# Low-part one-hots for four columns at once, and 55 scatter columns moved from the sort into attention

**Profiler page.** The page is one execution under the profiler, slowest core; times in us unless marked ns, Lnnn a source line. Parts: engine busy times, 40 slices in busy tenths (PEclk is TensorE's granted clock), DMA queues, the critical chain, the costliest instruction groups (busy, mean ns, idle before and its releaser), DMA issues. The chain is left out here.

```text
span 6529.9 us, 97132 instructions
## 1 busy us (share of the span) xinstructions
PE 4404.4 (67%) x18795; PEld 2961.2 (45%) x18795; DVE 3644.6 (56%) x7986; ACT 2029.4 (31%) x6928; POOL 3674.9 (56%) x3568
## 2 busy tenths in 40 slices
PE   5799955888888765991556665675565556417990
PEld 2455524666655554660344444354443344315660
DVE  8799975888888864335444444323444444530005
ACT  2488842777777750220000000130000000002221
POOL 0677776777777732673777777205777776020004
PEclk8999977898899976995776667787678767658995
DMA  3000004444544464114333333203333334333113
GB/s 106 1 1 1 1 27 111 121 120 121 120 120 120 119 83 137 52 40 152 102 102 103 102 103 102 38 23 92 102 102 103 103 103 83 106 124 99 53 59 124
DMA packets 451146, 567.92 MB, mean 87 GB/s; under 512 B 199029, under 2 KB 346613, under 8 KB 450829
## 3 DMA queue, kind: packets, MB, share of 16 engines
q0 software_dynamic: 154144, 359.82, 21.6%
q1 hardware_dynamic: 245889, 155.79, 8.6%
q10 hardware_dynamic: 51052, 51.61, 2.3%
HBM read 474.21 MB, written 99.17 MB: 88 GB/s over the span
## 5 line engine op out<-in xcount | busy, mean ns | idle before, releaser
L933 POOL DMA_INDIRECT conv_sent<-t_x,conv_few x1664 | 1624.8, 976 | 656.5 <-issue 465.4
L1690 PE MATMUL conv_sum<-conv_sent,conv_oh 128*128 128x256 f32 x3328 | 1261.8, 545 | 1033.5 <-DMA conv_sent<-t_x,conv_few 682.7
L1690 PEld LDWEIGHTS conv_sum<-conv_sent,conv_oh 128*128 128x128 f32 x3328 | 863.7, 272 | 1431.1 <-DVE acc_conv L1709 972.8
L1709 DVE TENSOR_TENSOR acc_conv<-acc_conv,conv_sum 128x256 f32 x1664 | 701.2, 421 | 1188.8 <-PE conv_sum L1690 823.8
L1021 POOL DMA_INDIRECT attend_rows<-t_h,attend_few x880 | 923.8, 1050 | 343.8 <-issue 268.7
L1121 ACT ACTIVATE attend_wr<-attend_rows,attend_wr 128x64 f32<-128x64 f32 x3520 | 863.3, 333 | 3.6
L947 ACT COPY conv_few<-idx_d 128x4 int32 (+1 forms) x416 | 80.5, 193 | 2079.0 <-DMA conv_sent<-t_x,conv_few 2079.0
L293 POOL DMA_INDIRECT slots_dst<-sort_few x481 | 599.5, 1246 | 164.8 <-issue 135.3
L1081 PE MATMUL attend_ps_sum<-attend_wr,attend_oh 128*128 128x260 f32 x1760 | 555.1, 446 | 103.2 <-DVE acc_heads L1227 103.1
L654 PE MATMUL sort_acc<-sort_masks,sort_l 128*128 128x440 f16 x3128 | 614.1, 348 | 5.2
L1152 DVE TENSOR_REDUCE attend_pmax<-attend_ps_max 128x4 f32<-128x1024 f32 x440 | 536.7, 1220 | 5.8 <-PE attend_ps_max L1058 3.6
(11 more groups left out here) (480 smaller groups left out, 6205.5 us busy)
## 6 DMA issues: line engine op xcount, KB each, us to landing
attend_line<-locals SPq DMA_DIRECT2D x110, 256.0 KB, 3.5
conv_sent<-t_x,conv_few POOLq DMA_INDIRECT x1664, 2.8
experts_w<-in_L_ffn_w_dram SPq DMA_DIRECT2D x16, 1024.0 KB, 10.1
attend_rows<-t_h,attend_few POOLq DMA_INDIRECT x880
slots_in<-zeros SPq DMA_DIRECT2D x1, 8192.0 KB
experts_x<-slots_in SPq DMA_DIRECT2D x8, 1024.0 KB, 6.0
slots_dst<-sort_few POOLq DMA_INDIRECT x481
slots_out<-experts_y POOLq DMA_DIRECT2D x8, 896.0 KB, 10.5
```

The costliest lines, as they stand in the source:

```text
L933: pool.indirect_dma_start(out=ring[:, QUAD * h + k, :], out_offset=None, in_=table[:, :], in_offset=bass.IndirectOffsetOnAxis(ap=few[:, h, ...
L1690: pe.matmul(ps_sum[:, QUAD * (k % 2) + m, 0:D], oh[:, QUAD * k + m, :], sent[:, QUAD * k + m, :], start=True, stop=True).then_inc(scattere ...
L1709: dve.tensor_tensor(here, here, ps_sum[:, QUAD * (k % 2) + m, 0:D], ALU.add).then_inc(added, 1)
```

**Starting point.**

| what | value |
|---|---|
| median of 3 runs | 6514.9 us (6514.89 to 6519.64) |
| the profiled execution's own time | 6531.54 us |
| its span in the profile | 6529.9 us |
| PE busy | 4404.4 us (67%) |
| DVE busy | 3644.6 us (56%) |
| POOL busy | 3674.9 us (56%) |
| ACT busy | 2029.4 us (31%) |

**Reference program.**

```python
x = x + _L0_gnn_ref(_layernorm(x, axis=-1), jnp.stack([src, dst]), W, a_l, a_r)
# in it
h = (x @ W).reshape(n, 4, 64)
e = leaky_relu(hl[row] + hr[col], 0.2)          # row = src, col = dst
ee = exp(e - segment_max(e, row)[row])
out_h = segment_sum((ee / segment_sum(ee, row)[row]) * h[col], row)
...
x = x + _L0_ffn_ref(_layernorm(x)[None], ...)    # experts
x = x + _L1_gnn_ref(_layernorm(x), edge_index, ...)  # graph convolution: sums over dst
x = x + _L1_ffn_ref(_layernorm(x)[None], ...)    # routed experts
```

**Patch.** The low one-hots of four columns are made by one comparison instead of four. Its first operand is a table in which every value 0 to 127 stands four times in a row, its second the four low parts, repeated 128 times; the result has the four columns innermost, so ACT reads each column with a stride of four elements. ACT waits once for four columns. The table and the float16 low parts lie in memory of the sort that is free by then. The sort scatters 440 columns (40 batches of 11) instead of 481 (37 of 13), `project_heads` 49 instead of 63 (7 instead of 9 for each of seven groups), and attention 55: behind every second group of gathers POOL issues one scatter, whose three index values for each partition ACT has copied out before.

```diff
@@ -39,10 +39,10 @@
 BOTH = (TILES + 1) // 2
 MIDDLE = 14
 LOW_BITS, ONE, SECOND = 11, 4, 4096
-MIDST = 9
-EACH = 13
-FIRST = (EC - LATER * BATCH - MIDST * GROUPS) // EACH
-assert FIRST * EACH + MIDST * GROUPS + LATER * BATCH == EC
+MIDST, WITHIN = 7, 55
+EACH = 11
+FIRST = (EC - LATER * BATCH - WITHIN - MIDST * GROUPS) // EACH
+assert FIRST * EACH + MIDST * GROUPS + WITHIN + LATER * BATCH == EC
 HEADS, HD = 4, 64
 ZROW = NP - 1
 LOW = -1.0e38
@@ -226,7 +226,9 @@
         off = sb("off", [P, 2 * BOTH], F32)
         col_i, col_f, endc = sb("col_i", [TILES, 2], I32), sb("col_f", [TILES, 1], F32), sb("endc", [TILES, 1], F32)
         ge = sb("ge", [TILES, TD], F32)
-        lo1 = sb("lo1", [EP, U, P], F16)
+        plo16 = turn_lo[:, :].bitcast(F16)[:, 0:EC + QUAD]
+        each4 = turn_at[:, :].bitcast(F16)[:, 0:P * QUAD].rearrange("p (v q) -> p v q", q=QUAD)
+        lo1 = sb("lo1", [EP, U // QUAD, P, QUAD], F16)
         l12 = sb("l12", [EP, U, 2, P], F16)
         dlo, dhi = sb("dlo", [EP, U, P], F16), sb("dhi", [EP, U, TILES], F16)
         few = sb("few", [EP, 4, B, 3], I32)
@@ -440,8 +442,8 @@
             dve.wait_ge(shifted[t], 2 * TILES + 10)
             step(dve.tensor_tensor(halves(tmp_i[:, :]), halves(key[:, :]), accs[1][0:EP, :, 0:HC], ALU.add))
             step(dve.tensor_scalar(key[:, :], tmp_i[:, :], 127, None, ALU.bitwise_and))
-            lo, at = (plo, ptile) if t == "src" else (turn_lo, turn_at)
-            step(dve.tensor_copy(lo[:, :], key[:, :]))
+            lo, at = (plo16[:, 0:EC], ptile) if t == "src" else (turn_lo[:, :], turn_at)
+            step(dve.tensor_copy(lo, key[:, :]))
             step(dve.tensor_scalar(key[:, :], tmp_i[:, :], 7, None, ALU.arith_shift_right))
             step(dve.tensor_copy(at[:, :], key[:, :]))
             if t == "dst":
@@ -471,15 +473,17 @@
             dve_rank(dve, "src", MIDDLE, BOTH - 1)
             dve_offsets(dve, "src", c.buc_s)
             dve_positions(dve, "src")
-
+            dve.tensor_copy(each4[:, :, :], c.iota16[0:EP, 0:P].unsqueeze(2).broadcast_to([EP, P, QUAD])).then_inc(beyond, 1)
+            dve.wait_ge(beyond, 6)

             def factors(t, k, turn):
                 dve.wait_ge(spread, t + 1)
-                dve.tensor_scalar(lo1[:, k, :], c.iota16[0:EP, 0:P], plo[:, bass.ds(t, 1)], None, ALU.is_equal
-                                  ).then_inc(place_ready, 1)
                 if k % QUAD == 0:
                     dve.wait_ge(spread, t + QUAD)
                     many = min(QUAD, EC - t) if isinstance(t, int) else QUAD
+                    dve.tensor_tensor(lo1[:, k // QUAD, :, 0:many], each4[:, :, 0:many],
+                                      plo16[:, bass.ds(t, many)].unsqueeze(1).broadcast_to([EP, P, many]), ALU.is_equal
+                                      ).then_inc(place_ready, 1)
                     for to, of, wide in ((dlo, dst_lo, P), (dhi, dst_hi, TILES)):
                         dve.tensor_tensor(to[:, k:k + many, :],
                                           c.iota16[0:EP, 0:wide].unsqueeze(1).broadcast_to([EP, many, wide]),
@@ -538,10 +542,11 @@
                     spread_out(t, b, b % 4)

             def pay(t, k, turn):
-                act.wait_ge(place_ready, t + 1)
+                if k % QUAD == 0:
+                    act.wait_ge(place_ready, (U // QUAD) * turn + k // QUAD + 1)
                 act.wait_ge(spread, t + 1)
-                nc.scalar.activation(l12[:, k, 0, :], lo1[:, k, :], ACT.Copy, scale=pay1[:, bass.ds(t, 1)])
-                nc.scalar.activation(l12[:, k, 1, :], lo1[:, k, :], ACT.Copy, scale=pay2[:, bass.ds(t, 1)]
+                nc.scalar.activation(l12[:, k, 0, :], lo1[:, k // QUAD, :, k % QUAD], ACT.Copy, scale=pay1[:, bass.ds(t, 1)])
+                nc.scalar.activation(l12[:, k, 1, :], lo1[:, k // QUAD, :, k % QUAD], ACT.Copy, scale=pay2[:, bass.ds(t, 1)]
                                      ).then_inc(paid, 1)
             stepped(act, [(0, pay)], EC, U)

@@ -967,10 +972,12 @@
     gathered = [sem(f"gathered{k}") for k in range(2 * ROWS)]
     lined = [sem(f"lined{k}") for k in range(2)]
     coded = [sem(f"coded{k}") for k in range(ROWS)]
+    listed, strewn = sem("listed"), [sem(f"strewn{k}") for k in range(ROWS // 2)]
     with ExitStack() as ctx:
         sb = lambda name, shape, dt: ctx.enter_context(nc.sbuf_tensor(f"attend_{name}", shape, dt))
         ps = lambda name, shape, dt=F32: ctx.enter_context(nc.psum_tensor(f"attend_ps_{name}", shape, dt))
         few = sb("few", [P, ROWS, OCT], I32)
+        some = sb("some", [EP, ROWS // 2, 3], I32)
         row = sb("rows", [P, ROWS * OCT, RW], F32)
         line = sb("line", [P, 2, OCT * P], F16)
         keys = sb("keys", [P, 2, OCT * P], BF16)
@@ -1021,7 +1028,15 @@
                         pool.indirect_dma_start(out=row[:, OCT * k + m, 0:TW], out_offset=None, in_=c.t_h[:, :],
                                                 in_offset=bass.IndirectOffsetOnAxis(ap=few[:, k, m:m + 1], axis=0)
                                                 ).then_inc(gathered[2 * k + h], 16)
+                if k % 2 == 0:
+                    pool.wait_ge(listed, (ROWS // 2) * turn + k // 2 + 1)
+                    pool.sem_inc(passed, 1)
+                    pool.indirect_dma_start(out=c.slots_dst[:, :], in_=some[:, k // 2, 1:3], in_offset=None,
+                                            out_offset=bass.IndirectOffsetOnAxis(ap=some[:, k // 2, 0:1], axis=0)
+                                            ).then_inc(strewn[k // 2], 16)
             stepped(pool, [(0, fetch)], OCTS, ROWS)
+            for k in range(ROWS // 2):
+                pool.wait_ge(strewn[k], 16 * ((WITHIN - k + 1) // 2))

         @block.tensor
         def _(pe):
@@ -1099,6 +1114,9 @@
             act.sem_inc(weighed, ROWS * OCT)
             for k in range(ROWS):
                 nc.scalar.copy(few[:, k, :], c.idx_s[:, OCT * k:OCT * k + OCT]).then_inc(copied, 1)
+                if k % 2 == 0:
+                    at = FIRST * EACH + MIDST * GROUPS + k // 2
+                    nc.scalar.copy(some[:, k // 2, :], c.trio[:, :, at:at + 1].rearrange("p w a -> p (w a)")).then_inc(listed, 1)

             def evict(o, k, turn):
                 act.wait_ge(turned, o + 1 + ROWS)
@@ -1107,6 +1125,11 @@
                 if not isinstance(o, int) or o + ROWS < OCTS:
                     nc.scalar.copy(few[:, k, :], c.idx_s[:, bass.ds((o + ROWS) * OCT, OCT)]
                                    ).then_inc(copied, 1)
+                    if k % 2 == 0:
+                        at = FIRST * EACH + MIDST * GROUPS + (ROWS // 2) * turn + k // 2 + ROWS // 2
+                        act.wait_ge(strewn[k // 2], 16 * turn + 16)
+                        nc.scalar.copy(some[:, k // 2, :], c.trio[:, :, bass.ds(at, 1)].rearrange("p w a -> p (w a)")
+                                       ).then_inc(listed, 1)

             def exponentials(o, k, turn):
                 act.wait_ge(scored, o + 2)
```

**Outcome.** Run time went down by 0.96%.

| | before | after |
|---|---|---|
| median | 6515.6 us (6514.89 to 6519.64, 4 runs) | 6454.3 us (6449.2 to 6456.92, 4 runs) |
| span of the profiled execution | 6529.9 us | 6447.5 us |
| first operation after placing (DVE) | 903.8 | 886.2 |
| POOL's last scatter of the sort | 964.4 | 875.2 |
| codes handed to the DMA | 930.2 | 912.4 |

The kernel is 61.3 us faster by the medians, a ratio of 0.9904 with an interval of 0.9887 to 0.9921. The rows without "long" are points of time in the profile, in us. "100 groups" runs from the first to the 101st copy of the keys on ACT.

What follows compares the result with a forecast made beforehand. The prediction took DVE to bound placing, with PE right behind, and POOL to pace `project_heads`. Sort 36, `project_heads` 14 and attention -5 summed to 45 us gained: 6470 us, between 6452 and 6492.

Steps and rivals of the forecast that it cites:

- Placing was said to gain 19 us: In the sort's placing: DVE bounds it, a lighter DVE can win about 23 us before PE sets the pace; 19 us counted.
- DVE was said to shed at least 0.4 us in four columns: In placing: four comparisons of 272 ns become one of at most 679 ns, shedding at least 0.4 of 3.2 us.
- The sort was said to gain 36 us: End of the sort: falls to DVE and the store, 930 less 19, plus 20 and 7 us, about 938 instead of 974.
- POOL's end was said to move to about 905 us: End of the sort: POOL drops 41 scatters of about 1.26 us from an undisturbed tail, its end moving from 964 to 905.
- `project_heads` was said to be paced by POOL and to gain 14 us: In `project_heads`: POOL sets the pace; two fewer scatters for each of seven groups are 17.6 us, 14 counted.
- Attention was said to lose 5 us: In attention: 55 more scatters fill POOL's idle time and make it level with the rest; 0 to 12 us lost, 5 counted.
- The strongest way to slower: In attention: POOL paces outright, scatters add 74 us, only 17 + 14 saved: 6558 us; chance of slower 0.03.

**Why the prediction was right in its direction and too small in its size.**

The prediction was 6470 us, within 6452 to 6492; 6454.3 were measured, so the gain was 61 us and not 45.

**The main cause of the 61 us is that POOL's scatters no longer end the sort, and hold up `project_heads` less.** With the scatters moved and the comparisons left as they were, the kernel took 6466.3 us, 54.4 us less than before on that chip. With the new comparison alone it took 6507.6, 13 less. Before, POOL's last scatter of the sort left at 964.4 us, 34 us after DVE had finished and handed over the codes; in the changed kernel it leaves at 875.2, before placing is over. With the move alone the next stage began 36.5 us earlier and `project_heads` took 17.1 us less, 53.6 us in all.

- *Placing was said to gain 19 us, with PE setting the pace next.* It gained 17.6 us (first operation after it at 886.2 us instead of 903.8). In 400 us of placing PE is busy for all 400, and DVE waits for it. This step held. DVE was said to shed at least 0.4 us in four columns, and its busy time for them fell by 0.41 us, from 3.17 to 2.76. The new comparison takes 425 ns, and its neighbour of the same size, which was the bound used for it, 685 ns. The Trainium skill, "VectorE: DVE Perf Modes", section "What auto-detection actually checks", has the rule: two results per cycle when every tensor is 16-bit with a step of 1 or -1. The trace agrees: the new comparison has its four columns innermost in all three tensors, the neighbour has one operand that repeats a single value innermost.

- *The sort was said to gain 36 us, its next end being the codes' store, counted as 20 us for the store and 7 for the barrier.* This is the step that failed, by its size. The next stage began at 924.2 us and not near 938, so the gain was 50.2 us. The store and the barrier together took 11.8 us, not 27. The codes land 10.6 us after their issue, two small stores issued behind them land by 923.8 us, and the next stage begins 0.4 us after that, so the barrier itself is 0.4 us and not 7. The profile before had the time of the store already, hidden under POOL. Its list of DMA issues from 928 to 945 us says:

```profile
codes<-sort_masks SPq DMA_DIRECT2D x1, 3520.0 KB, 10.7
```

  Before, 10.0 us lay between POOL's last scatter and the next stage, but these 10 us belong to an end by POOL: they came back (943.5 to 953.5) with the new comparison alone, where POOL ended last again. The scatters themselves land about 2.1 us after their issue there, and what fills the rest is not shown. On the store, the Trainium skill, "DMA: Bandwidth & Descriptors", section "Specifications", gives 435 GB/s as the fabric's ceiling and about 358 GB/s as the HBM limit of a core. Estimates from these two for 3,520 KB (3.6 million bytes) are 8.3 and 10.1 us. The trace shows 10.6 us from issue to landing, 340 GB/s in the mean, and up to 424 GB/s in slices of 2.1 us, which is above the second figure.

- *POOL's end was said to move to about 905 us, since 41 scatters of 1.26 us go from a tail where nothing disturbs them.* The sum itself gives 964.4 - 51.7 = 912.7 us, and the tail was not undisturbed: under DVE's long comparisons before, single scatters took 4.21, 3.56 and 7.22 us. With the move alone the last scatter left at 893.2 us, 71 us earlier, so each of the 41 was worth 1.7 us. POOL still ended ahead of the store, so this error did not change the forecast.

- *`project_heads` was said to be paced by POOL and to gain 14 us.* It gained 15.0 (132.1 to 117.1 us), and 17.1 in the kernel with the move alone. DVE's waits in this stage for POOL's results (`heads_rstd`) fell from 36.0 us before to 17.2 in the changed kernel. This step held, and POOL still holds DVE up in this stage.

- *Attention was said to lose 5 us because POOL becomes level with the rest.* Its 100 groups lost 5.2 us, but not through the scatters, so this step missed and the agreement of its number is luck. With the 55 scatters left out, 100 groups took 1162.4 us, against 1162.3 with them. With the 55 scatters and the old comparisons they took 1156.4 us, against 1157.1 before. POOL did come close to level. With 110 scatters, where POOL never waits, a DMA and its gap cost 1.346 us. An estimate from this for 55 scatters is eight and a half DMAs in 11.44 us, of the 11.62 that a group takes, and before it was eight in 10.77 of 11.57 us. That is why 55 were free and why 110, nine DMAs in 12.11 us, were not: with one scatter behind every group the kernel took 6518.2 us, and nothing of the gain was left. From its first gather to its last sum the whole of attention was even 8.0 us shorter in the profile after (1314.6 instead of 1322.6 us), through its last ten groups, where the DMA engines are nearly always busy. Whether the change has a part in that is not shown.

What the 5 us in 100 groups come from stays open. In all four kernels with the new comparison 100 groups took 1161.5 us or more (with 110 scatters POOL hides it), in both without it 1157.1 or less, and the code of attention is the same. The trace puts it at DVE: from a stretch of 1080 us, the idle time marked "issue" before the sums was 41.0 and 41.4 us without the comparison and 45.3, 46.0 and 45.4 with it. DVE's program before attention is shorter with the comparison. Whether the place of the loop in memory matters was not tried.

The strongest way to slower, in which POOL paces attention outright and each scatter adds 1.35 us, was real, but begins beyond 55 scatters: with 110 the kernel took 64 us more than with none.

**What to carry to other kernels.**

When two engines race to the end of a stage, work out both ends, and take the time of what follows each of them (here a store of 10.7 us, which the trace before had shown) from its own row, not from the gap behind the other one. Work that is off the path in one stage can be carried to any stage where its engine has time left, but only up to that time: 55 scatters in attention cost nothing, 110 cost it 60 us (1375.1 us in all instead of 1315.4 with none). The changed kernel moved more than it had to: POOL is done with the sort 37 us before the codes, and `project_heads` still has 17.2 us of waits for POOL, so more of its scatters could be tried in the sort.

**What was not expected of the hardware.**

- POOL's scatters beside DVE's comparisons take longer than alone: 0.96 us at the end of the sort before, where DVE is idle, but a mean of 1.23 us in placing before and 1.16 after. In the regular rhythm of the changed kernel they alternate:

```profile
872.14 1.40 POOL L295 DMA_INDIRECT slots_dst<-sort_few  x1 [0.30 <-issue]
873.84 1.07 POOL L295 DMA_INDIRECT slots_dst<-sort_few  x1 [0.30 <-issue]
875.21 1.40 POOL L295 DMA_INDIRECT slots_dst<-sort_few  x1 [0.30 <-issue]
```

  The Trainium skill, "GPSIMD Engine Reference", section "1. Specifications", says that GpSimd shares its interfaces to SBUF with VectorE and contends with its instructions in a 2-port perf mode or with two SBUF inputs. The trace fits that: while DVE ran an instruction with two such inputs of 7.49 us before, the scatter beside it took 7.22 us.

- Between two of POOL's indirect DMAs there is a gap of 0.30 us even where nothing holds POOL up: from 1500 to 1560 us with 110 scatters every gap is 0.30 or 0.31 us. A wait of 0.3 us put down to ACT is best read as this gap and not as spare time.

- A change in one stage moved the pace of another, with the same code, by 0.4% (100 groups of attention in 1162 us instead of 1157), and it did so in each of the three kernels with the new comparison in which POOL does not set that pace.
